# Low parts of the weights last, idle products left out, and new orders in a two-layer transformer kernel

## The edit

Tile 0's QKV products get a function of their own. In each half it issues, for two chunks one after the other, the high products and then those of the activations' low part, each waiting only for the chunk's high part (`chunk_hi`); the four products with the weights' low parts come at the end, each pair waiting for its chunk's low part. The idle products in front of tile 0's natural scores go, and the other three counts of idle products shrink. The orders of all five engines are new; on TensorE the two QKV products of tile 1 now stand among the natural scores of tile 0, and VectorE drains tile 0's first half (`d`, `e`) before the low parts of chunks 2 and 3 (`I`).

```diff
-WARM_START, WARM_SECOND, WARM_CHUNK, WARM_SCORES = 15, 7, 5, 2
+WARM_START, WARM_SECOND, WARM_CHUNK = 11, 5, 4
...
     "tensor": spelled("tensor",
-        "cdcdddgwhghhhhhihghcjhjjijhdhcdgjhjjhkijdgjhjjhhkjhjhjjihgjhkhjjhkhjjhjjhjihjhoohdjjhhjjkjhjgjjhkhjjihjhkkjhjj"
+        "cdcdgwhdhghdghhihhhchijjdhjcdgjhjhjhkjihjgdjhhjjkjhgjihkhjhjjhjhkhoojhjhjjhjihjhjhkkhjjjhgjjhdjjhjhjjjijhhkkjhh"
...
     "vector": spelled("vector",
-        "abIaIbcIIdcdefedfdahabhhehhfhhbhechfhdhecdhefhlfdhhhhhhlhhhhhhhhelhofdhhhephqhlhhhhhhfohlprhhqlhshhrhhthopqsJt"
+        "abcIaIbdeIIfcdaeahfdhbehfdhhhehhcfhbdhcdehhfhehlfdhhhlhhhhhlhohhhhehfhhlhdhhphhhhqhhehfolphqrhhhrshhtshhJlAtBo"
...
     "scalar": spelled("scalar",
-        "bIIcbIIcffgwgfibgcjfijIbjjcgjfjfijIjgIjjjjjjnijgjjjjjjnijjfjIjnjjjjjgjjfijjIjjjjjjjnqjjjgijrjjjqnjjjjjjjjrjnIs"
+        "bcIIbIIcfgfgfgbiwcfIibjjcjgfjjjjifgjnjIjjjginjjjjjIjjjjijjjfjjgnjjjjjjjnijjIjjjjIjqjfjjjjgjijjrqIjjjnjrjjjsjjj"
...
             def product(...):
                 for k in pieces:
-                    if unit in FIRST_PRODUCTS and k % 2 == 0:
-                        if unit == FIRST_PRODUCTS[0] and k:
-                            keep_warm(WARM_CHUNK, *zeros)
-                        wait_split(pe, 2 * unit[2] + k // 2)
...
+            def first_qkv(hf):
+                unit, x, first = ("QKV", 0, hf), tile_columns(0), hf * W_HALF
+                dst, cut = bank(unit)[:, 0:W_HALF], slice(first, first + W_HALF)
+                open_unit(unit)
+                wait_turned(("xT", 0))
+                for half in (0, 1):
+                    if (hf, half) == (0, 1):
+                        keep_warm(WARM_CHUNK, *zeros)
+                    pe.wait_ge(chunk_hi, 2 * hf + half + 1)
+                    pieces = (2 * half, 2 * half + 1)
+                    for k in pieces:
+                        nc.tensor.matmul(dst, xT_hi[:, k, x], w_hi[:, k, cut], start=(k == 0), stop=False)
+                    wait_low(("xT", 0))
+                    for k in pieces:
+                        nc.tensor.matmul(dst, xT_lo[:, k, x], w_hi[:, k, cut], start=False, stop=False)
+                for k in range(KT_HID):
+                    if k % 2 == 0:
+                        wait_split(pe, 2 * hf + k // 2)
+                    ins = nc.tensor.matmul(dst, xT_hi[:, k, x], w_lo[:, k, cut], start=False, stop=(k == KT_HID - 1))
+                close_unit(ins, unit)
+
             def qkv(n, hf):
+                if n == 0:
+                    first_qkv(hf)
+                    return
...
                     if at == [0, 0, 0, 0]:
                         pe.wait_ge(masks_loaded, 16 * 5)
-                    if at[0] == 0:
-                        keep_warm(WARM_SCORES, sel_sb[:], sel_sb[:].unsqueeze(1).to_broadcast([P, BANK // P, P]))
                     natural(*at)
```

More of the change, by code:

```diff
@@ L247 @@
     "tensor": spelled("tensor",
-        "cdcdddgwhghhhhhihghcjhjjijhdhcdgjhjjhkijdgjhjjhhkjhjhjjihgjhkhjjhkhjjhjjhjihjhoohdjjhhjjkjhjgjjhkhjjihjhkkjhjj"
-        "hjjhkjhojojhjjgjirkhjjhkkjjjhshjjjrjhjkkhjjhojhoujjjijsvJjjjkkjjrujjvjjsjCjjJjDjjjjkkkkCodoDuGvJdrgsCvuGJDghhh"
-        "ChdhhGDihdhGjjgjihhjhjjhkhjjhjkhjghjhjijhjhjjkkjjjhhjjjhjjhjjhjjkkkjjiojjojjjkjjjjkjjjkjjjrjjjkksoouvJrsvuJ"),
+        "cdcdgwhdhghdghhihhhchijjdhjcdgjhjhjhkjihjgdjhhjjkjhgjihkhjhjjhjhkhoojjhjhjjihjhjhkkhjjjhgjjhdjjhjhjjjijhhkkjhh"
+        "jjkhjjhojhjojjgjjjrihkkkhjjjhhjjrjsjjhjjhsjjjhjhujviJjokkkkjjjojuCjjjvjjJjjrDjsjjjjCkkkkudoodvJrGDsgCvuGJDhhhg"
+        "ChdDhiGhdhGhjgjhijhjhjhkhjjjhjjhjhkgjjjihhjjkkhjjjhjhjjhjjhjjhjjjojijjkkkjjjojjkjjjkjjjkjjjrjjkksoouvJrsvuJ"),
     "vector": spelled("vector",
-        "abIaIbcIIdcdefedfdahabhhehhfhhbhechfhdhecdhefhlfdhhhhhhlhhhhhhhhelhofdhhhephqhlhhhhhhfohlprhhqlhshhrhhthopqsJt"
-        "AlBrCJsDABlCtEFdoepqfDJAEBrdesFtCfJABhDhhEChFhhdDhEeFfhdehhhhfhhhhhlhhhhhlhhoplqrlsntopqrJstJ"),
+        "abcIaIbdeIIfcdaeahfdhbehfdhhhehhcfhbdhcdehhfhehlfdhhhlhhhhhlhohhhhehfhhlhdhhphhhhqhhehfolphqrhhhrshhtshhJlAtBo"
+        "pqlCJArBsCDEtldopqeFJAdrBfDseEtFCfJAhDBhhCEFhdhDEheFhfdhehhhfhhhhhlhhhhhhhhlolpqrlsntopqrJstJ"),
     "scalar": spelled("scalar",
-        "bIIcbIIcffgwgfibgcjfijIbjjcgjfjfijIjgIjjjjjjnijgjjjjjjnijjfjIjnjjjjjgjjfijjIjjjjjjjnqjjjgijrjjjqnjjjjjjjjrjnIs"
-        "jIjujjisjjjjjqjjjurjBIjjjCjjsjjDjnjjBCnFdDufqGdrBgFsCfuGDgBCFdGDiFfdGgijjjjjfjjjjIIgjjijjjjjnjjjjjjjjjjjjjinjj"
-        "jjjjjjjjjjjqjjjjjjnrnsuqrsu"),
+        "bcIIbIIcfgfgfgbiwcfIibjjcjgfjjjjifgjnjIjjjginjjjjjIjjjjijjjfjjgnjjjjjjjnijjIjjjjIjqjfjjjjgjijjrqIjjjnjrjjjsjjj"
+        "jjjujiIjInsjBjjjjujCjjjqjjrDjjBjsjnjCjdFnudqIrGfDBgsFCufGDBgCFdDiGFdfGgjijjjfjjjjjjjgjijjjjnIjjjjjjjjjjjjjijjj"
+        "njjjjjjjjnjjjqjjjjjrnsuqrsu"),
     "gpsimd": spelled("gpsimd",
-        "aaddadaeddIdIndIndpneIneIqpnqnIpAqIeIDAnndpqDAdADdDdInInpqnpq"),
+        "aaddaddaIddeedIennnedIpInpIqqnIAnIIpqADnndpqADdADIdDdnInpnqpq"),
     "sync": spelled("sync",
-        "iHHiHiHiiHiiHHiHJJJiHiHiiJJJ"),
+        "HiHiiHiHiiHHiHHJiJHiJJHiiiJJ"),
 }
@@ L849, in _ @@
             uses_seen, turned_seen = [0] * WORK_BANKS, [0]
-            FIRST_PRODUCTS = [("QKV", 0, 0), ("QKV", 0, 1)]
             def open_unit(unit, needs=()):
```

## The computation

```python
x = x + attn_a(layernorm(x), w_qkv, b_qkv, w_dense, b_dense)
x = x + ffn(layernorm(x), W_base, b_base, A_w, B_w, router_w, cores)
x = x + attn_b(layernorm(x), Wq, Wk, Wv, Wo)
x = x + ffn(layernorm(x), W_base, b_base, A_w, B_w, router_w, cores)

# in both attentions
qkv = x @ w.T (+ bias);  q, k = rope(q), rope(k)
out = softmax(causal(q @ k.T * scale)) @ v @ w_out.T (+ bias)
# in both ffn
y = x @ W_base.T + b_base
y = y + 2 * (sum over experts e of softmax(x @ router_w.T)[e] * (x @ A_w.T @ cores[e])) @ B_w.T
```

## Baseline

| | value |
|---|---|
| time, median of 3 runs | 223.62 us (222.78 to 223.9) |
| the profiled execution's own time | 223.53 us |
| its span, slowest core | 221.4 us (cores 219.5 to 221.4) |
| TensorE (PE) busy | 210.4 us, 95% |
| VectorE (DVE) busy | 164.3 us, 74% |
| ScalarE (ACT) busy | 141.0 us, 64% |
| GpSimd (POOL) busy | 82.0 us, 37% |
| chain that ended last | PE 72%, DVE 8%, ACT 5%, DMA 5% |

### Profiler output for the unedited kernel

One profiled execution on the slowest core, in us unless ns is written; L12 is line 12 of the kernel. 1 busy time (PEld: TensorE's weight loads), 2 busy tenths in 40 slices (PEclk: granted clock), 3 DMA queues, 4 the chain that ended last, 5 costly groups with the idle time before them and its releaser, 6 DMA issues.

```text
span 221.4 us, 4045 instructions; the slowest of 8 cores (219.5 to 221.4 us)
## 1 busy us (share of the span) xinstructions
PE 210.4 (95%) x1331; PEld 149.4 (67%) x1331; DVE 164.3 (74%) x486; ACT 141.0 (64%) x299; POOL 82.0 (37%) x131
## 2 busy tenths in 40 slices
PE   6989989999999999999999999999999989999973
PEld 5769667875668645747685856998785655636961
DVE  2367887899999899899856346686968989362852
ACT  2552859588865796668757973576368868387120
POOL 3734370733540281924433922352120451103020
PEclk9999999999999999999999999999999999999997
DMA  5996005033002000031012000000023000000011
GB/s 113 239 254 139 7 6 189 0 104 99 3 3 73 1 1 3 0 99 49 0 19 79 3 24 0 3 25 0 0 53 118 26 4 0 15 14 0 0 47 47
DMA packets 7539, 10.30 MB, mean 47 GB/s; under 512 B 2176, under 2 KB 4304, under 8 KB 7520
## 3 DMA queue, kind: packets, MB, share of 16 engines
q1 hardware_dynamic: 7520, 10.06, 16.2%
HBM read 8.91 MB, written 0.52 MB: 43 GB/s over the span
## 4 chain that ended last, share of the span: by engine, by line
PE 72%; DVE 8%; ACT 5%; DMA 5%; POOL 4%; issue 2%; SPq 2%; ACTq 0%; DVEq 0%
PE scores L997 12%; PE work L967 11%; PE ctx_ps L1016 11%; PE work L913 9%; PE work L919 8%; PE work L915 8%; PE work L895 6%; PE scores L1002 4%; DMA probs<-in_w 4%; POOL w_lo L616 2%; DVE rowmax L1230 2%; POOL x_sb L566 1%; ACT QT L659 1%; DMA QT<-minus_max 1%; PE work L1097 1%
## 5 line engine op out<-in xcount | busy, mean ns | idle before, releaser
L768 ACT ACTIVATE probs<-scores 128x512 f32<-128x512 f32 (+1 forms) x128 | 66.2, 571 | 22.3 <-PE scores L997 13.8
L997 PE MATMUL scores<-QT,KT 128*128 128x512 f32 (+1 forms) x128 | 48.3, 434 | 0.6 <-DMA QT<-minus_max 0.6
L967 PE MATMUL work<-KT,QT 128*128 128x384 f32 (+11 forms) x144 | 44.2, 383 | 1.7 <-DVE rowmax L1230 0.8
L1226 DVE CUSTOM_DVE_ANT_0 work<-work,seen_sb 128x288 f32<-128x288 f32 (+7 forms) x64 | 34.8, 604 | 0.7 <-PE work L967 0.4
L967 PEld LDWEIGHTS work<-KT,QT 128*128 128x128 f32 x144 | 25.6, 190 | 13.7 <-issue 5.1
L997 PEld LDWEIGHTS scores<-QT,KT 128*128 128x128 f32 x128 | 23.5, 190 | 12.4 <-ACT probs L768 8.0
L1016 PE MATMUL ctx_ps<-probs,V 128*32 128x512 f32 (+1 forms) x256 | 30.1, 574 | 0.0
L557 POOL TENSOR_TENSOR rstd<-veps,neghalf 128x1 f32<-128x1 f32 x14 | 8.3, 595 | 40.4 <-DVE veps L1145 34.3
L580 POOL TENSOR_TENSOR rot<-qk,sin_sb 128x160 f32<-128x160 f32 (+1 forms) x24 | 12.6, 547 | 28.1 <-DVE qk L1169 18.9
L588 POOL TENSOR_TENSOR cT_lo<-ctx_turned,cT_hi 128x256 fp32r<-128x256 f32 x11 | 8.3, 755 | 38.0 <-ACT cT_hi L695 38.0
L1230 DVE TENSOR_REDUCE rowmax<-work 128x2 f32<-128x128 f32 (+7 forms) x48 | 19.8, 462 | 2.5 <-PE work L976 2.5
(11 more groups left out here) (132 smaller groups left out, 440.6 us busy)
## 6 DMA issues: line engine op xcount, KB each, us to landing
stage<-in_w SPq DMA_DIRECT2D x6, 384.0 KB, 4.3
stage<-in_wd SPq DMA_DIRECT2D x4, 512.0 KB, 3.6
stage<-in_wf SPq DMA_DIRECT2D x2, 536.0 KB, 4.0
x_sb<-in_x SPq DMA_DIRECT2D x4, 256.0 KB, 6.1
probs<-in_w SPq DMA_DIRECT2D x2, 384.0 KB, 8.3
x_own<-x_sb SPq DMA_DIRECT2D x4, 128.0 KB, 2.5
b_sb<-in_b SPq DMA_DIRECT2D x2, 192.0 KB, 8.5
QT<-minus_max SPq DMA_DIRECT2D x24, 4.0 KB
```

Of the source, the lines that this page charges most:

```text
L768: nc.scalar.activation(probs[:, s % RING, lo:hi], scores[:, s % SCORE_BANKS, lo:hi], ACT.Exp).then_inc(exp_done, 1)
L967: ins = nc.tensor.matmul(bank(unit)[:, 0:len(gs) * keys], QT[:, n % QRING, q, j * P:(j + 1) * P], KT[:, gs[0]:gs[-1] + 1, 0:keys], start=T ...
L997: ins = nc.tensor.matmul(scores[:, s % SCORE_BANKS, lo:hi], KT[:, g, i * P:(i + 1) * P], QT[:, n % QRING, g // 2, lo:hi], start=True, stop ...
L1226: drained(nc.vector.tensor_tensor_reduce(bank(unit)[:, 0:keys], bank(unit)[:, 0:keys], seen[:, BANK - keys:BANK], 1.0, MASKED, ALU.add, AL ...
```

## Measured

Faster: a run takes 1.3% less time than it did.

| | before | after |
|---|---|---|
| time, median of 4 runs | 223.56 us (222.78 to 223.9) | 221.06 us (219.51 to 221.24) |
| the profiled execution's own time | 223.53 us | 219.51 us |
| its span, slowest core | 221.4 us | 217.4 us |
| mean granted clock by core | 0.995 to 1.000 | 0.982 to 0.992 |

The change makes the kernel faster by 1.3%: ratio 0.9869, 95% interval 0.9834 to 0.9904, or 2.5 us by the medians. The profiled execution of after was the fastest of its four, so its trace shows 4.0 us where the medians show 2.5.

The account below looks back on a forecast made before the run. TensorE was taken as the bound; 3.6 us of idle products plus 1.3 us of earlier end gave a 4.9 us ceiling, of which 3.1 us was counted: 223.6 - 3.1 = 220.5 us, range 218.0 to 223.6 us with 8 chances in 10.

Parts of the forecast that it names:

- its largest term, the idle products: Tile 0's eight natural-score steps: removing 16 idle products, 0.45 us a pair, takes 3.6 us out of TensorE's stream.
- its second, the earlier end of tile 0's products: Tile 0's second half: issuing high products first, low ones last, ends this stage 1.3 us earlier; added to the ceiling.
- TensorE is full, so what leaves its stream counts in full: Behind the start: TensorE busy 19.48 of 20 and 39.88 of 40 us, so removals count fully if other engines follow.
- The second half's products end 1.3 us earlier: Tile 0's second half: low parts end at 16.46 us, about 0.4 us of products remain, ending near 16.9, not 18.20.
- Under two thirds of the ceiling arrives: Whole kernel: of the 4.9 us ceiling somewhat under two thirds, 3.1 us, arrives, as some idle products only filled waits.
- VectorE has little room: VectorE busy 19.04 of 20 and 38.00 of 40 us, falling to 26.16 of 40 only from 100 us on.
- The rival, the clock falls: Clock halves, some 4 us of products take twice as long: about 226 us; slower by over 0.5% given 0.13.
- the stretch that was named: Products behind TensorE's longer wait for the second half's weights, between about 12 and 16 us, were to run at half clock.

## Review

### Why the prediction was right or wrong

The forecast was 220.5 us, the measured time 221.06 us. The direction and the size held (a gain of 2.5 us for a forecast 3.1), but the sum was put together wrongly: its largest term, the idle products, measured as nothing; its second, the earlier end of tile 0's products, holds only against the new orders; and the place where the time is gained had no term.

**Main cause.** The gain comes from the new orders of the engines behind the first 40 us. TensorE has 1288 products besides the idle ones; from the point where 1126 of them were left, the kernel before ran another 180.6 to 181.5 us and the changed one 177.0 to 177.3 us (the six cores whose traces are complete). The new orders with the old first products ran 176.9 to 178.0 us from there, and the old orders with the new first products 180.5 to 181.5 us, so it is the orders and not the first products. Part of it is less waiting and the larger part is less busy time for as many products: on core 3 TensorE was busy 174.15 us for 1127 products behind 40 us before the change and 171.22 us for 1128 after it. Which move in the orders brings this is not shown, as they were only changed together, and the three smaller counts of idle products at the start were never tried by themselves.

**What the new first products are for.** In the first 40 us the change gains nothing: that same point was reached at 39.8 us before and at 40.0 us after. The new first products, with the weights' low parts last, keep the new orders from losing there. With the new orders but the old first products the kernel took 223.36 us, about as before, and reached the point at 42.3 us; with the new first products in the old orders it took 226.65 us against 223.91 us before, and reached it at 42.3 us, too. In the new order VectorE takes the activations' low part first, then drains and sums tile 0's first half, and only then makes the last two low parts of the weights. TensorE can bear that only if it wants those low parts last. With both, the turn of tile 0's queries starts at 17.42 us; with the new orders and the old products at 19.50 us, at equal clock, behind a wait of 3.16 us.

**TensorE is full, so what leaves its stream counts in full: this step failed.** The prediction took 3.6 us for the 16 idle products in front of tile 0's natural scores. Put back into the changed kernel, they left it at 220.84 us. Taken alone from the kernel before, they made it slower, 225.04 us. A busy share of 95% counted them as work. They stood partly in waits for ScalarE and VectorE, and they held the clock: without them it read 0.50 from 30 to 35 us in the kernel before, and in the changed kernel 0.66 from 20 to 25 or 0.68 to 0.74 from 30 to 35 us, by the core, where it had been 1.00. The share misled a second time: 39.88 of 40 us busy left no room on paper, and yet the same number of products later took 2.9 us less of busy time.

**The second half's products end 1.3 us earlier: right in kind, mis-sized.** They ended at 17.38 us, not 16.9, 0.8 us earlier than before. The low parts came at 16.70 us for a forecast 16.46, and 0.7 us of low products stood behind them, not 0.4 us. Against the kernel before it brought nothing by 40 us. Against the new orders with the old first products it is worth 2.4 to 2.5 us.

**Under two thirds of the ceiling arrives: no row stood behind this factor.** That 3.1 us came out near 2.5 us is luck: a term of 3.6 us measured as nothing, and some 3.9 us behind 40 us in the profiled executions were not in the sum. That execution of the changed kernel was the fastest of its four (219.51 us), so the medians show less.

**VectorE has little room: true, and no limit.** It was busy 18.53 of 20 us and 37.09 of 40 us behind 40 us (19.04 and 38.00 before), and TensorE still had 19.93 of 20 and all of 40 us.

**The rival, the clock falls: it came true and was too small to turn the sign.** It fell on every core, but mostly not in the stretch that was named, right behind the wait for the second half's weights: on three cores in 20 to 25 us and on five in 30 to 35 us. On one core, twelve products of tile 1's first half took 3.75 us at 20.35 us (about 0.32 us each but the first) and the twelve like them of its second half 2.19 us at 26.34 us at full clock: 1.6 us lost. With idle products in two of the waits, two cores that kept their clock spanned 215.1 and 215.4 us, one that did not 217.3 us; a third that kept it had its weights later and spanned 218.3 us. By these one fall costs a core 1.6 to 2 us; that the whole kernel would gain them was not shown.

The Trainium skill, "TensorE: Matmul & The Clock Gate", section "A second HAM failure mode: psum-queue depth-cycling", says that short pauses between groups of products, too, can make the clock swing between its two levels. This trace agrees: in the changed kernel TensorE's longest wait between 12 and 20 us was 0.89 us, and the clock fell behind them.

### What to carry to other kernels

Before idle work of an engine is counted as a gain, look at what would stand in its place and at the clock behind it: take it out alone, and read the clock row of each core. When orders change throughout a kernel, count the real products that the bounding engine has issued by a fixed time in both traces: that says in which part the time was gained, and it may not be the part that the change seems to be about. A busy share of nearly all says that an engine rarely waits, not that its products could not go faster. Where a product is a sum of parts that come at different times, put the part whose input comes last at the end, and give the engine that makes the parts the same order: here that form alone, in an order that did not fit it, made the kernel 2.7 us slower.

### What the runs showed of the hardware

The clock fell without any long wait. On the changed kernel's core 0 TensorE was busy 2.51 of 4 us and 3.44 of 4 us in the two stretches before the fall, with no wait over 0.89 us. It is also decided core by core: with six idle products more, in one execution and with nearly the same busy time from 12 to 20 us (3.94 and 3.32 of 4 us on core 3, 3.82 and 3.26 on core 4), core 3 read 1.00 and core 4 read 0.66 from 20 to 25 us. The changed kernel's cores spanned 215.1 to 218.8 us in its second execution, and the slowest gives the time.
